# 192 bytes of padding ahead of the transposed activations hT in the attention stage

## The edit

A tile of 48 float32 (192 bytes per partition), which nothing reads or writes, is allocated between tab and hTh. All later tiles of the attention stage lie 192 bytes higher. Wh, Wl and the tiles of the two later stages stay where they were.

```diff
         with ExitStack() as c1:
             tab = sb(c1, "tab", [P, IDN])
+            sb(c1, "hT_gap", [P, 48])
             hTh = sb(c1, "hTh", [P, KC, P], F32R)
             hTl = sb(c1, "hTl", [P, KC, P], F32R)
             xt = sb(c1, "xt", [P, D])
```

## The computation

```python
h = rmsnorm(layernorm(x), attn_norm_w)
q = h @ q_w; k = h @ k_w            # 512 x 512 each
v = h @ v_w; g = h @ g_w            # 512 x 1024 each
o = chunk_retention(rope(q) * DK ** -0.5, rope(k), v)
h = (rmsnorm(o, gnorm_w) * silu(g)) @ o_w + residual
x = x + (h + (silu(gate) * y) @ down_w)      # gate, y = rmsnorm(h) @ gate_w
x = x + sparsify_2to4(silu(n @ w_gate) * (n @ w_up)) @ w_down   # n = layernorm(x)
```

## Where the time went without the edit

| | before |
|---|---|
| time, median of 3 runs | 2776.47 us (2776.44 to 2776.94) |
| the profiled execution, its time | 2776.89 us |
| its span in the profile | 2775.1 us |
| granted TensorE clock, mean | 0.999 |
| TensorE busy | 2748.7 us, 99% of the span |
| VectorE busy | 1295.7 us, 47% |
| ScalarE busy | 713.4 us, 26% |
| TensorE's share of the chain that ended last | 97% |
| matmuls of hTh/hTl with Wh/Wl | 3 x 768, of 13,664 |

### Its profile

The page is one execution under the profiler, slowest core; times in us unless marked ns, Lnnn a source line. Parts: engine busy times, 40 slices in busy tenths (PEclk is TensorE's granted clock), DMA queues, the critical chain, the costliest instruction groups (busy, mean ns, idle before and its releaser), DMA issues.

```text
span 2775.1 us, 33909 instructions
## 1 busy us (share of the span) xinstructions
PE 2748.7 (99%) x13664; PEld 2271.2 (82%) x13664; DVE 1295.7 (47%) x1847; ACT 713.4 (26%) x1184; POOL 175.3 (6%) x303
## 2 busy tenths in 40 slices
PE   7999999999999999999999999999999999999999
PEld 6888888888888788888888888888888888888887
DVE  6544544544544443212222245655555575554444
ACT  4222222222222251222122233222222242222221
POOL 1111111111111100000000000000000000000000
PEclk9999999999999999999999999999999999999999
DMA  4000000000001131001110133122222342122101
GB/s 154 16 18 21 15 15 23 15 15 23 15 15 52 41 114 46 31 15 45 45 40 6 45 106 107 46 76 76 76 76 85 112 137 76 60 73 78 60 30 46
DMA packets 71157, 148.77 MB, mean 54 GB/s; under 512 B 4928, under 2 KB 16320, under 8 KB 67008
## 3 DMA queue, kind: packets, MB, share of 16 engines
q1 hardware_dynamic: 71104, 148.01, 15.6%
HBM read 97.66 MB, written 50.33 MB: 53 GB/s over the span
## 4 chain that ended last, share of the span: by engine, by line
PE 97%; DVE 1%; ACT 1%; issue 0%; DMA 0%; POOL 0%; DVEq 0%; ACTq 0%; POOLq 0%
PE ps L344 30%; PE ps L346 29%; PE ps L345 29%; PE ps L1108 2%; PE ps L1095 1%; PE ps L1112 1%; PE ps L1050 1%; PE ps L1120 1%; PE ps L1085 1%; PE ps L1144 1%; PE ps L1035 0%; DVE Wl L338 0%; DMA stage<-L_attn_v_w 0%; ACT Wh L336 0%; DVE h2Tl L894 0%
## 5 line engine op out<-in xcount | busy, mean ns | idle before, releaser
L344 PE MATMUL ps<-h2Th,Wh 128*128 128x512 f32 x1728 | 673.4, 390 | 1.4 <-DVE h2Tl L894 1.1
L345 PE MATMUL ps<-h2Tl,Wh 128*128 128x512 f32 x1728 | 673.2, 390 | 0.0
L346 PE MATMUL ps<-h2Th,Wl 128*128 128x512 f32 x1728 | 673.1, 390 | 0.0
L344 PEld LDWEIGHTS ps<-h2Th,Wh 128*128 128x128 f32 x1728 | 324.5, 188 | 69.9 <-DVE h2Tl L894 2.0
L346 PEld LDWEIGHTS ps<-h2Th,Wl 128*128 128x128 f32 x1728 | 324.6, 188 | 67.2
L345 PEld LDWEIGHTS ps<-h2Tl,Wh 128*128 128x128 f32 x1728 | 324.5, 188 | 66.9
L344 PE MATMUL ps<-Wh,hTh 128*128 128x512 f32 x768 | 317.3, 413 | 4.5 <-DVE hTl L757 2.2
L345 PE MATMUL ps<-Wl,hTh 128*128 128x512 f32 x768 | 304.6, 397 | 0.0
L346 PE MATMUL ps<-Wh,hTl 128*128 128x512 f32 x768 | 304.5, 397 | 0.0
L900 DVE TENSOR_TENSOR u<-ps,sg 128x512 f32<-128x512 f32 x88 | 60.9, 692 | 406.7 <-ACT sg L668 406.6
L998 DVE TENSOR_TENSOR hh<-ps,sg 128x512 f32<-128x512 f32 x128 | 88.5, 691 | 308.0 <-ACT sg L718 308.0
(11 more groups left out here) (130 smaller groups left out, 3600.6 us busy)
## 6 DMA issues: line engine op xcount, KB each, us to landing
xt<-L_attn_hidden_states SPq DMA_DIRECT2D x32, 256.0 KB, 2.7
x_dram<-rc SPq DMA_DIRECT2D x32, 256.0 KB, 2.1
x2t<-x_dram SPq DMA_DIRECT2D x8, 1024.0 KB, 5.6
res<-L_attn_hidden_states SPq DMA_DIRECT2D x8, 1024.0 KB, 5.1
y_dram<-res SPq DMA_DIRECT2D x8, 1024.0 KB, 4.3
x2t<-y_dram SPq DMA_DIRECT2D x8, 1024.0 KB, 5.6
res<-y_dram SPq DMA_DIRECT2D x8, 1024.0 KB, 5.5
xTh_dram<-h2Th SPq DMA_DIRECT2D x8, 1024.0 KB, 4.0
```

The source lines that it names most:

```text
L344: pe.matmul(dst, lh, rh, start=start, stop=False)
L345: pe.matmul(dst, lh, rl, start=False, stop=False)
L346: return pe.matmul(dst, ll, rh, start=False, stop=stop)
```

## Forecast, written ahead of the run

The prediction took TensorE to bound the kernel in the attention stage. From 2776.5 us, 2,304 projection matmuls saving 6.3 ns each (14.5 us, taken as 14.0) gave 2762.5 us, between 2759 and 2769.

## Measured

Run time stayed within half a per cent, down by 0.4%.

The kernel with the padding took 2765.44 us (2765.24 to 2765.84, 6 runs) against 2776.59 us (2776.44 to 2776.94, 6 runs) before: 11.15 us less, a ratio of 0.996 with a 95% interval of 0.9947 to 0.9973.

What follows compares the result with a forecast made beforehand.

Steps and rivals of the forecast that it cites:

- The cause: Attention-stage projections: hTh standing 64 bytes past a multiple of 256 from Wh and Wl makes matmuls 233.6 ns, not 227.3 ns.
- That TensorE bounds the stage: Attention stage: matmuls follow each other without idle time, so their cost goes straight into the time; almost nothing lost to waits.
- That moving the identity against the transposes' inputs matters little: Attention-stage transposes: only the identity changes its place against its inputs; no cost was entered for it.
- the size of the saving: Attention-stage projections: 2,304 matmuls save 6.3 ns each, 14.5 us, taken as 14.0 us.
- the first one or two of each run: Start of each run of projection matmuls: another pace there, the reason for taking 14.0 us instead of 14.5 us.
- The out projection was forecast to stay as it was: Attention-stage out projection: W1h and onTh move together and keep their distance, so no saving was entered.

## Looking back

### Why the prediction was right, and the term that was off

The forecast was 2762.5 us, with 2759 to 2769 as its range; measured were 2765.44 us. Its direction, its cause and its place in the program held, and the saving was 11.15 us instead of 14.0 us.

**The cause.** The projections q, k, v and g had their stationary operand hT 64 bytes past a multiple of 256 from the moving operand W, and matmuls at such a distance start 233 ns apart for as long as they run; at a multiple of 256 they settle at 227 ns. The forecast read this out of the trace of the kernel before, where the out projection of the same stage and the FFN on the same W were faster. It is shown by two runs. With hT alone moved, and the later tiles back at their places modulo 256, the kernel took 2765.98 us against 2776.63 us. With W moved by the same 192 bytes, so that hT has the addresses of the change but the old distance, it took 2776.67 us. So it is neither the address of hT nor the other tiles, but the distance.

**That TensorE bounds the stage,** so that its pace goes into the time, held: a step fell from 29.86 to 29.47 us, its narrow matmuls and transposes took 7.11 us in both, and between 40 us and the end of the stage a single wait was new, 0.3 us for VectorE in one step. The next stage starts 11.14 us earlier and the program ends 11.1 us earlier.

**That moving the identity against the transposes' inputs matters little** held too: that rest of the step did not change.

**The step that failed is the size of the saving**: 6.3 ns for each of 2,304 projection matmuls, less 0.5 us for "the first one or two of each run", 14.0 us in all. Over the whole stage, added up from the start of each run of projections to the start of what follows it, the projections took 560.2 us before and 549.8 us after: 10.4 us. It measured less, since a run of projections needs about seven matmuls to settle after the narrow matmuls: in a v projection after the change five intervals took 232 ns each before the rest ran at 226 ns. Four runs in each step are broken so, two of them only 12 matmuls long. The forecast's 72 x 6.3 ns is 0.45 us a step. Measured in one step were 0.14 us for q and k, 0.12 us for v and 0.04 us for each half of g, 0.34 us together. Why a run takes several matmuls to settle stays open.

**The out projection was forecast to stay as it was,** as its own operands keep their distance. It took 178.6 us over the stage before and 177.6 us after, 0.05 us less in the step shown. That 1.0 us was in no term of the forecast and brought the time nearer to it by luck. (Both groups together saved 0.2 us more than the stage, whose start and narrow matmuls took that much longer.) The forecast named the identity as the only thing that changes its place against what it is used with, but onTh and onTl change theirs against Wh and Wl too, from 64 past a multiple of 256 to a multiple. The pace of the projections ahead is not what decides here: with hT alone moved they settled at 227 ns too, and the out projection still took 5.49 us, as before.

The Trainium skill, in "TensorE: Matmul & The Clock Gate", section "Step-by-step: what each phase is for", says that TensorE has two independent read ports to SBUF, and that loading the next tile's weights takes no SBUF read bandwidth from the running matmul. By that rule the distance between the two operands would change nothing. The traces differ: the same matmuls with the same weight loads start 233 or 227 ns apart by this distance alone, and the measurement decides. What in the chip makes the distance count was not isolated. One observation points to the load of the next stationary operand beside the current moving one: with the later tiles back at their old places, the out projection has its own operands a multiple of 256 apart, and still its first ten intervals are 231 ns each, while onTh stands 64 bytes off the W that streams in the projection ahead; with the change, where that distance is a multiple too, they are 226 ns each. That reading is argued, not shown.

### What to carry to other kernels

Where one group of matmuls is a few per cent slower than another of the same shape and nothing is waited for, compare the distances between starts in the timeline rather than durations, and then the distance in SBUF between the stationary and the moving tile; in this kernel a small unused tile that made it a multiple of 256 bytes bought 0.4%. Distances of 0, 64 and 128 bytes past a multiple were measured, no others. Count the gain for long unbroken runs only: here the first matmuls after each break kept a slow pace, and about a quarter of the arithmetic saving went that way. Test such a cause from both sides, by moving one operand alone and by moving both.

### What the hardware showed that was not expected

- The pace settles late. At a distance of a multiple of 256 a run goes from 232 to 226 ns after about seven matmuls; at 64 bytes off it stays at 233 ns for all 24.
- 128 bytes off is not half way to a cure: 232 ns between starts, and 2774.94 us in all.
- A group of matmuls can start slowly though its own operands stand right. The out projection's 24 matmuls took 5.49 us before, 5.49 us with hT alone moved, behind projections that had settled, and 5.44 us with the change. Only in the last of these does onTh too stand a multiple of 256 from the W of the projections ahead.
